# A four-layer cross-attention kernel: small inputs of two layers loaded a layer ahead, and more unread matmuls on TensorE

### What is the reference?

```python
x = layer0(x, ctx, ctx)          # two cross-attentions over 16 heads, then a GELU MLP
x = layer1(x, ctx, float_mask)   # 32 query heads on 8 key heads, then a LayerNorm
# layer 2: 16 heads of 16 over 512 normalised context keys, a boolean mask per key
a = layer_norm(ctx)
scores = einsum('bhtd,bhsd->bhts', heads(x @ Wq.T), heads(a @ Wk.T)) * scale
attn = softmax(where(mask[:, None, None, :], scores, -inf))
x = x + tanh(gate) * (heads_joined(attn @ heads(a @ Wv.T)) @ Wo.T)
# layer 3: 16 heads over 512 context keys and 256 own keys, an integer mask per context key
h = concat([ctx, x], axis=1)
attn = softmax(where(full_mask, einsum('bkhd,bnhd->bhkn', q, kmat) / DH, -inf))
y = attn_out @ out_w + out_b + x
out = gelu(rmsnorm(y) @ mlp_w1 + mlp_b1) @ mlp_w2 + mlp_b2 + x
```

### Which lines change?

Mask, biases, gate and norm rows of layers 2 and 3 get tiles that live through all three layers (KeyInputs) and are loaded on SyncE's queue during layer 1, not at the start of their own layer. The mask row is kept in a tile of 128 partitions, zero but for its first row, so that its matmul contracts over 128 rows and not over one. Jobs ("idle", n) of two unread products follow each score step of layers 2 and 3, and some value jobs change places. Unread products are also put at the end of attention0 (14), ahead of two waits in each MLP, ahead of the two last waits of layers 1 to 3 (5 and 4), and 3 instead of 2 between the first scores of layer 1.

```diff
@@ idle_products
     for _ in range(count):
-        pe.matmul(bank, sh.ctx_hi[:, 0, 0:P], sh.ctx_hi[:, 0, :], start=True, stop=True)
+        last = pe.matmul(bank, sh.ctx_hi[:, 0, 0:P], sh.ctx_hi[:, 0, :], start=True, stop=True)
+    return last
@@ attention0, TensorE
                 learned_out(a)
+            idle_products(pe, sh, sh.one(0), 14)
@@ mlp, TensorE
             if tokens is not None:
+                idle_products(pe, sh, sh.one(3), 14)
                 pe.wait_ge(normed, NT)
...
             last.then_inc(turned, 1)
+            idle_products(pe, sh, sh.one(3), 6)
             pe.wait_ge(h_split, KD)
@@ masked_attention, SyncE
             for G in range(1, NG):
                 load_shift(G)
+                if G < 6:
+                    small2.load(sp, G - 1)
+                    small3.load(sp, G - 1)
@@ masked_attention, TensorE
                 elif n % 2:
-                    idle_products(pe, sh, sh.one(3), 2)
+                    idle_products(pe, sh, sh.one(3), 3)
...
+            idle_products(pe, sh, sh.one(0), 5)
             pe.wait_ge(back_used, NG)
...
+            idle_products(pe, sh, sh.one(0), 4)
             pe.wait_ge(attn_ready, KD)
@@ KeyMasked
         if own_keys:
-            fill = [[ctx(1)], [own(1)], [("sq", 1), ("v", 0)], keys(2, 0, 1), keys(2, 2) + keys(3, 0), keys(3, 1, 2)]
-            self.jobs = [("x",), ctx(0), ("v", 1), own(0), ("q",), ("sq", 0)] + keys(0, 0, 1, 2) + keys(1, 0, 1, 2)
-            after = [("v", 2)]
+            fill = [[ctx(1)], [own(1)], [("sq", 1)], keys(2, 0, 1), keys(2, 2) + keys(3, 0), keys(3, 1, 2)]
+            self.jobs = [("x",), ctx(0), own(0), ("q",), ("v", 0), ("sq", 0)] + keys(0, 0, 1, 2) + keys(1, 0, 1, 2)
+            after = [("v", 1), ("v", 2)]
         else:
-            self.jobs = [ctx(0), ctx(1)] + keys(0, 0, 1) + [("v", 0), ("v", 1), ("x",)] + keys(1, 0, 1) + [("q",), ("sq", 0), ("sq", 1)]
+            self.jobs = [ctx(0), ctx(1)] + keys(0, 0, 1) + [("x",), ("v", 0)] + keys(1, 0, 1) + [("q",), ("v", 1), ("sq", 0), ("sq", 1)]
...
-            self.jobs += fill[n]
+            self.jobs += fill[n] + [("idle", n)]
@@ KeyInputs (new)
+    def load(self, sp, n):
+        if n < len(self.sources):
+            tile, dram = self.sources[n]
+            sp.dma_start(tile[:], dram).then_inc(self.loaded, 16)
@@ Selectors
-        self.mask_column = sb("mask_column", [1, P], FP32R)
+        self.mask_column, self.mask_row = sb("mask_column", [P, P], FP32R), sb("mask_row", [P, S], FP32R)
@@ key_masked_attention, SyncE
-            sp.dma_start(mask_raw[:], mask_dram).then_inc(mask_loaded, 16)
-            if norm_dram is not None:
-                sp.dma_start(norm_rows[:], norm_dram.partition_broadcast(P)).then_inc(norm_loaded, 16)
-            sp.dma_start(cols[:], cols_dram).then_inc(cols_loaded, 16)
-            sp.dma_start(rows[:], rows_dram.partition_broadcast(P)).then_inc(small_loaded, 16)
-            if gated:
-                sp.dma_start(gate[:], gate_dram.partition_broadcast(P)).then_inc(small_loaded, 16)
@@ key_masked_attention, TensorE
+                if x[0] == "idle":
+                    idle_products(pe, sh, bank, 2).then_inc(job_done, 1)
+                    return
...
+            idle_products(pe, sh, sh.one(0), 5)
             pe.wait_ge(back_used, NG)
...
+            idle_products(pe, sh, sh.one(0), 4)
             pe.wait_ge(attn_ready, KD)
```

More of the change, by code:

```diff
@@ L1191, in low, with masked_attention @@
             dve.tensor_tensor(self.mask_parts[:, n + 1, :], whole, upper_half(whole), ALU.subtract).then_inc(self.mask_split, 1)
-def masked_attention(nc, sh, sel, early, context_norm, next_weights):
+def masked_attention(nc, sh, sel, small2, small3, early, context_norm, next_weights):
     NS, NG, HD, KF = NS1, NG1, HD1, KF1
@@ L1617, in __init__ @@
         self.n_job = {x: n for n, x in enumerate(banked)}
-        self.n_act = {x: n + 1 for n, x in enumerate(x for x in banked if x[0] != "v")}
+        self.n_act = {x: n + 1 for n, x in enumerate(x for x in banked if x[0] not in ("v", "idle"))}
         self.n_dve = {x: n + 1 for n, x in enumerate(x for x in banked if x[0] in ("k", "x", "q", "v"))}
@@ L1629, with __init__ @@
 NG = 4
+class KeyInputs:
+    def __init__(self, nc, ctx, semaphore, name, mask, cols, rows, gate=None, norm=None):
+        sb = lambda n, s, d=FP32: ctx.enter_context(nc.sbuf_tensor(name + n, s, d))
+        self.mask_raw, self.cols, self.rows = sb("mask_raw", [1, S], mask.dtype), sb("cols", [P, 4]), sb("rows", [P, 2 * D])
+        self.gate = sb("gate", [P, 1])
+        self.norm_rows = None if norm is None else sb("norm_rows", [P, 2 * D])
+        self.gated = gate is not None
+        self.sources = [(self.mask_raw, mask), (self.cols, cols), (self.rows, rows.partition_broadcast(P))]
+        if gate is not None:
+            self.sources.append((self.gate, gate.partition_broadcast(P)))
+        if norm is not None:
+            self.sources.append((self.norm_rows, norm.partition_broadcast(P)))
+        self.loaded, self.total = semaphore("loaded", name + "in"), 16 * len(self.sources)
+    def load(self, sp, n):
+        if n < len(self.sources):
+            tile, dram = self.sources[n]
+            sp.dma_start(tile[:], dram).then_inc(self.loaded, 16)
 class Selectors:
@@ L1644, in clear @@
         pool.memset(self.mask_column[:].bitcast(FP32), 0.0).then_inc(self.blank, 1)
+        pool.memset(self.mask_row[:].bitcast(FP32), 0.0).then_inc(self.ready, 1)
     def build(self, pool, ident, kind):
@@ L1648, in build @@
             pool.wait_ge(self.blank, 2)
-            pool.memset(self.mask_column[:, ROWS_S - 1:P:64].bitcast(FP32), 1.0).then_inc(self.ready, 1)
+            pool.memset(self.mask_column[0:1, ROWS_S - 1:P:64].bitcast(FP32), 1.0).then_inc(self.ready, 1)
         for r in ((0, 2), (1,), (0, 1), (2,))[kind]:
@@ L1659, in build_columns, with key_masked_attention @@
         dve.tensor_reduce(self.ones_q[:], halves[:, :, ROWS_S - 1:ROWS_S], AX.XY, ALU.add).then_inc(self.columns, 1)
-def key_masked_attention(nc, sh, sel, L, k_src, ready, cols_dram, rows_dram, mask_dram, gate_dram, dest, next_weights, norm_dram=None):
+def key_masked_attention(nc, sh, sel, L, k_src, ready, small, dest, next_weights):
     SK, KT, KU, SU, STEPS, NS, LQT, LQ = L.SK, L.KT, L.KU, L.SU, L.steps, L.NS, L.QT, L.Q
     src_hi, src_lo = k_src
-    gated = gate_dram is not None
+    gated, with_norm = small.gated, small.norm_rows is not None
+    norm_rows, cols, rows, gate, mask_raw = small.norm_rows, small.cols, small.rows, small.gate, small.mask_raw
     SHIFTS = 4 * LQT
@@ L1673, in key_masked_attention @@
         var, root, rstd, newton = (sb(n, [P, XT]) for n in ("var", "root", "rstd", "newton"))
[L1674 to L1677, removed]
         x_t = [sb(f"x_t_{n}", [P, KD, Q], FP32R) for n in ("hi", "lo")]
@@ L1686, in key_masked_attention @@
         attn, av_sb = sb("attn", [P, LQT, D]), sb("av_sb", [P, LQ])
-        mask_row = sb("mask_row", [1, S], FP32R)
-        mask_raw = sb("mask_raw", [1, S], mask_dram.dtype)
+        mask_row = sel.mask_row
         neg_max, neg_parts = sb("neg_max", [P, 2, SHIFTS]), sb("neg_parts", [P, 2, 4, 2])
@@ L1694, in key_masked_attention @@
         attn_hi, attn_lo = (sb(f"attn_{n}", [P, KD, LQ], FP32R) for n in ("hi", "lo"))
-        names = ("norm_loaded stats_done mv_ready var_ready root_ready rstd_steps norm_scaled x_ready cols_loaded small_loaded mask_loaded mask_ready values_blank gate_ready "
+        names = ("stats_done mv_ready var_ready root_ready rstd_steps norm_scaled x_ready mask_ready values_blank gate_ready "
                  "job_done act_done dve_done "
@@ L1701, in key_masked_attention @@
                  "bias_added result_ready")
-        (norm_loaded, stats_done, mv_ready, var_ready, root_ready, rstd_steps, norm_scaled, x_ready, cols_loaded, small_loaded, mask_loaded, mask_ready, values_blank, gate_ready,
+        (stats_done, mv_ready, var_ready, root_ready, rstd_steps, norm_scaled, x_ready, mask_ready, values_blank, gate_ready,
          job_done, act_done, dve_done,
@@ L1707, in key_masked_attention @@
         block = ctx.enter_context(nc.Block())
-        NSM = 1 + gated
         av_bank = sh.one(7)[:, 0:LQ]
@@ L1802, in product @@
                         pe.wait_ge(act_done, L.n_act[before])
-                    else:
+                    elif before[0] != "idle":
                         pe.wait_ge(dve_done, L.n_dve[before])
+                if x[0] == "idle":
+                    idle_products(pe, sh, bank, 2).then_inc(job_done, 1)
+                    return
                 if x[0] == "x":
-                    if norm_dram is not None:
+                    if with_norm:
                         pe.wait_ge(x_ready, XT)
@@ L1924, in back @@
                 last.then_inc(back_done, 1)
-            pe.wait_ge(sel.ready, 13)
+            pe.wait_ge(sel.ready, 14)
             for x in L.jobs:
@@ L1970, in high @@
             def high(x):
```

(27 more changed lines are left out.)

### What did one profiled run look like?

The page is one execution under the profiler, slowest core; times in us unless marked ns, Lnnn a source line. Parts: engine busy times, 40 slices in busy tenths (PEclk is TensorE's granted clock), DMA queues, the critical chain, the costliest instruction groups (busy, mean ns, idle before and its releaser), DMA issues. The chain is left out here.

```text
span 596.6 us, 10996 instructions; the slowest of 8 cores (579.2 to 596.6 us)
## 1 busy us (share of the span) xinstructions
PE 509.9 (85%) x3766; PEld 398.2 (67%) x3766; DVE 383.5 (64%) x1036; ACT 319.8 (54%) x711; POOL 222.1 (37%) x307
## 2 busy tenths in 40 slices
PE   2889999999877799999974879999678996799936
PEld 2767999899766699989863854444454543666626
DVE  3588997779966887867843758883343462334525
ACT  2355656566635767657743346777323376233843
POOL 2174765565511865646850043321200023200430
PEclk9598999999999999999988899999866579759967
DMA  7910022222110021050002254000000100004000
GB/s 225 319 61 36 2 94 102 72 72 71 55 53 1 31 76 39 17 188 1 1 2 76 86 155 104 3 3 4 13 23 0 71 3 3 19 0 142 3 10 10
DMA packets 15595, 33.47 MB, mean 56 GB/s; under 512 B 2578, under 2 KB 7539, under 8 KB 15028
## 3 DMA queue, kind: packets, MB, share of 16 engines
q1 hardware_dynamic: 15540, 32.77, 17.0%
HBM read 29.76 MB, written 0.13 MB: 50 GB/s over the span
## 5 line engine op out<-in xcount | busy, mean ns | idle before, releaser
L417 POOL TENSOR_TENSOR probs<-probs,denom 128x512 f32<-128x512 f32 x64 | 66.8, 1043 | 76.4 <-DVE denom L794 76.1
L410 POOL TENSOR_TENSOR w_lo<-lent,w_hi 128x512 fp32r<-128x512 f32 x32 | 41.3, 1291 | 38.6 <-ACT w_hi L346 22.6
L783 DVE CUSTOM_DVE_ANT_0 junk<-bank,zeros,lk_logit 128x512 bf16<-128x512 f32 x64 | 47.6, 746 | 8.7 <-PE bank L35 4.2
L1525 DVE CUSTOM_DVE_ANT_0 l1masked<-bank,l1mask 128x512 f32<-128x512 f32 x64 | 41.3, 688 | 11.4 <-PE bank L1355 6.7
L667 ACT ACTIVATE probs<-bank,neg_max 128x512 f32<-128x512 f32 x64 | 43.9, 686 | 7.9 <-DVE neg_max L783 7.9
L564 PE MATMUL bank<-ident,probs 128*128 128x128 f32 x256 | 39.2, 276 | 10.2 <-POOL probs L417 10.2
L800 DVE TENSOR_TENSOR pt_lo<-bank,pt_hi 128x512 fp32r<-128x512 f32 x64 | 43.6, 681 | 6.7 <-ACT pt_hi L678 6.6
L678 ACT ACTIVATE pt_hi<-bank 128x512 fp32r<-128x512 f32 x64 | 38.1, 595 | 15.9 <-PE bank L564 15.9
L1470 ACT ACTIVATE l1pt<-bank 128x512 f32<-128x512 f32 x64 | 34.7, 595 | 15.4 <-PE bank L1386 14.8
L564 PEld LDWEIGHTS bank<-ident,probs 128*128 128x128 f32 x256 | 29.8, 141 | 17.8 <-POOL probs L417 13.8
L33 PE MATMUL bank<-pt_hi,v_hi 128*128 128x256 f32 x128 | 38.8, 303 | 0.0
(11 more groups left out here) (418 smaller groups left out, 1614.0 us busy)
## 6 DMA issues: line engine op xcount, KB each, us to landing
lent<-in_kv_dram SPq DMA_DIRECT2D x16, 512.0 KB, 3.4
fcraw<-in_wq_dram SPq DMA_DIRECT2D x10, 256.0 KB, 5.2
lent<-in_lk_dram SPq DMA_DIRECT2D x2, 1024.0 KB, 9.2
wo_raw<-in_wo_dram SPq DMA_DIRECT2D x1, 2048.0 KB, 21.1
wo_raw<-in_wo_dram SPq DMA_DIRECT2D x8, 256.0 KB, 3.6
fcraw<-in_fc_dram SPq DMA_DIRECT2D x2, 1024.0 KB, 7.0
fcraw<-in_l_w_dram SPq DMA_DIRECT2D x2, 1024.0 KB, 4.9
fcraw<-in_mlp_dram SPq DMA_DIRECT2D x2, 1024.0 KB, 6.7
```

Of the source, the lines that this page charges most:

```text
L410: pool.tensor_tensor(w_lo[:, p % 2, at:at + 2], raw, w_hi[:, p % 2, at:at + 2].bitcast(FP32), ALU.subtract).then_inc(w_split, 1)
L417: pool.tensor_tensor(probs[:, g % RING, :], probs[:, g % RING, :], denom[:, at].broadcast_to([P, S]), ALU.mult)\
L783: dve.tensor_tensor_reduce(out=junk[:, g % 2, :], in0=s_bank(g), in1=zeros[:].broadcast_to([P, S]), scale=-SC0, scalar=lk_logit[:, qt, h:h ...
L1525: dve.tensor_tensor_reduce(out=masked[:, n % 2:n % 2 + 1, :], in0=s_bank(n).rearrange("p (c k) -> p c k", c=1), in1=mask[:, qt:qt + 1, :], ...
```

### How long did it take before?

| | us |
|---|---|
| median of 3 runs | 602.48 (601.27 to 628.11) |
| profiled execution: time, and span of its slowest core (core 6) | 598.4, 596.6 |
| TensorE busy in that span | 509.9 (85%) |
| VectorE, ScalarE, GpSimd busy | 383.5, 319.8, 222.1 |
| mean granted TensorE clock, core 6 (all cores: 0.902 to 0.939) | 0.902 |

### What was expected?

TensorE at a halved clock was taken to bound the two key-masked layers. Gains 16.6 + 4.8 + 3 + 4 less 8 for new products gave about 20 us, with allowances 22: 580 us, range 567 to 592.

### Faster or slower?

Change in run time: -4.6%.

| | before | after |
|---|---|---|
| median of 4 runs, us | 601.88 (595.62 to 628.11) | 572.37 (568.48 to 575.58) |
| ratio, 95% interval | | 0.954 (0.944 to 0.964) |
| profiled execution: time, span of the slowest core | 598.4, 596.6 (core 6) | 573.01, 571.2 (core 5) |
| mean granted clock, all cores | 0.902 to 0.939 | 0.959 to 0.980 |

The account below looks back on a forecast made before the run.

Parts of the forecast that it names:

- Busy time times the missing clock as the yield: Layers 2 and 3: TensorE's busy time times the clock not granted is won back, 16.6 us and 4.8 us.
- waits at the start: Layer 2: earlier small inputs take some 1.5 us off TensorE's 3.11 us wait for first keys; layer 3 a like amount.
- The unread products in every step as what holds the clock: Slow stretches of layers 2 and 3: products in every step, deep mask and filled waits keep the clock near full.
- 8 us for all the new products on the path: Cost: two in each of 14 steps, about seven in layer 1; 35 at 0.23 us, 8 us at most.
- the forecast's rate of 0.23 us: Assumed cost of one added unread product at full clock, half of the 0.46 us read before.
- The ends of the layers and the MLPs at 4 us: Layer ends and both MLPs: their waits also cool TensorE; 4 us together, an estimate from the same pattern.
- The other side: Clock falls all the same, added products paid at half speed: about 618 us; slower was given 0.05.

### Why was the prediction right, and where it was not?

The main cause is the one forecast: TensorE ran at 1.2 instead of 2.4 GHz through much of layers 2 and 3 and the MLPs, and now it hardly does. Time at half clock fell from 81 to 10 us over the five stages behind the first attentions (first MLP, layers 1 to 3, last MLP; medians of the eight cores), and the sum of their lengths, the stage sum below, from 265.1 to 239.0 us, by 26.1. The whole kernel gained 29.5 us by the medians, ratio 0.954 (0.944 to 0.964); 22 were forecast, inside the range given. The Trainium skill, page "TensorE: Matmul & The Clock Gate", Part 1, gives these two levels as the cold and the warm state; the trace agrees, with stretches of layer 2 at 0.50 before and 1.00 after.

Four kernels, each with one part of the change more than the one ahead of it, show what gave the 26.1 us (stage sum, layers 2 and 3):

| kernel | stage sum, us | layer 2 | layer 3 |
|---|---|---|---|
| before | 265.1 | 77.5 | 69.8 |
| early inputs and new order of the jobs | 255.2 | 65.7 | 70.2 |
| and the mask product over 128 rows | 242.4 | 61.5 | 61.7 |
| and unread products at ends and waits, one more in layer 1's first scores | 236.7 | 58.8 | 64.3 |
| and two unread products after each score step: the whole change | 239.0 | 62.0 | 63.2 |

So the mask product gave most (12.8 us), then inputs and order (9.9) and the ends (5.7); the products in the score steps cost 2.3. The order in which the parts are put in matters: the ends are worth 9.1 us when they are the only part left out.

**Busy time times the missing clock as the yield (near in sum, in part by luck).** The forecast took TensorE's busy time in slow stretches of the slowest core, times the clock that was missing: 16.6 us for layer 2 and 4.8 for layer 3, and 1.5 each for waits at the start. Without any of the added unread products, whose cost it counted apart, layer 2 fell from 77.5 to 61.5 us and layer 3 from 69.8 to 61.7, by 16.0 and 8.1. The 4.8 came from a single stretch of 10 us, while layer 3 spent 24.0 us at half clock; and some 4.5 us of the gain are no clock at all, as the mask product below shows.

**The unread products in every step as what holds the clock (the step that failed).** The prediction named them first, together with the deeper mask product and the ends, did not weigh the three against each other, and charged 8 us for all the new products on the path. With the products after the score steps alone taken out the kernel took 569.5 us (0.957 of the kernel before, against 0.954 with them); layer 2 fell from 62.0 to 58.8 us and layer 3 rose from 63.2 to 64.3. In layer 2 they saved three cores 3.4 us at half clock and cost every core more than that was worth. In layer 3 they kept the score steps at full clock on all eight cores, where without them five lost it for 3.4 us or more. Added alone to the kernel with early inputs and new order they did hold the clock in the score steps of both layers, yet layer 2 grew from 65.7 to 69.3 us, as the clock then fell later in the layer. Their price, read where the score steps ran at full clock on both sides, is 3.1 us in layer 2 and 1.8 in layer 3, less than the 6.4 that the forecast's rate of 0.23 us gives for these 28. So they are one way to hold the clock, and the change already had two that cost nothing:

- *The order of the jobs*, for which the sum had no term. One value projection now stands between the query projection and the spreading of the queries, where TensorE had idled 1.93 us and the clock then fell on most cores. With the new order alone layer 2's score steps (the first two groups' scores and the stacks made between them) went from 22.9 to 13.6 us, with thin mask products and no added product; with the early inputs alone they stayed at 23.0, and with both they took 16.6, as five cores were at half clock for 6.8 us. The early inputs in turn take away the wait for the first keys, 0.3 to 5.5 us over the cores of the kernel before, and with them the start of layer 2 is short on every core (15.8 to 16.3 us), where with the order alone three cores of eight took 23.1 to 25.3. Layer 3 as a whole gained nothing: with the new order its score steps grew from 21.2 to 25.5 us.
- *The mask product over 128 rows*, which had no term of its own either. Added to inputs and order it took the score steps of layer 2 from 16.6 to 13.0 us and those of layer 3 from 25.5 to 18.5, at full clock on seven cores. Part of that is no clock: two copies and a mask product follow each other in 1.07 us with the one-row product and in 0.70 with the deep one, both at full clock. The starts of the two layers, with about the same time at half clock, and the score steps of cores that ran at full clock either way got some 4.5 us shorter together; the other 8.3 of the 12.8 us are clock. The Trainium skill, page "TensorEngine Tiling (Array Packing)", section "Key Properties", says that a change of tiling mode drains TensorE; the trace agrees in so far as the stream loses 0.37 us at each one-row product among 128-row ones, but that this is such a change no run here shows. With the one-row product put back into the whole change the kernel took 580.4 us and the stage sum rose by 10.7: 3.0 in layer 2, all of it this price, and 7.6 in layer 3. There the start alone got 4.7 us longer, with 10.2 instead of 3.4 us at half clock ahead of its first mask product; what leads to that is open.

**The ends of the layers and the MLPs at 4 us (mis-sized).** With the products at ends and waits taken out of the whole change, the stage sum was 9.1 us longer: 3.1 in the first MLP, 1.2 in the last, and 1.2, 2.2 and 1.4 in layers 1 to 3. The MLPs alone make up the 4 us. In layer 2 most of the rest is in the part behind the score steps (33.1 against 31.7 us, with 6.2 us at half clock against none), in layer 3 too (31.6 against 30.7).

**The other side (clock falls all the same, 618 us).** It did not come, save on two of eight cores: there the part of layer 2 behind the score steps still fell to half clock for 17 and 27 us, and the layer took 5 and 9 us longer. One of the two is the slowest core of the profiled execution. Why the clock falls there on some cores only is open.

The Trainium skill, page "TensorE: Matmul & The Clock Gate", section "Loop structure matters more than you think", ties a cold engine to long waits between matmuls. The trace differs in one point: in the score steps of layer 2 before, TensorE was busy 9.25 of 10 us at a clock of 0.50, its longest wait there 0.9 us, with products of one and of 49 rows among the others. With the one-row products made 128 rows deep the clock held there; whether that is by their rows or by the time that they no longer lose was not separated.

### What carries over to other kernels?

Read the granted clock by stage and count the time at half clock; where TensorE is the limit, half of that time is the most that a change can win by the clock. Before adding unread matmuls, move real ones: an independent projection put into a short wait held the clock at no cost in layer 2, as a mask product padded to 128 rows did in both layers; unread products on top of them cost 3.2 us in one layer and gave back 1.1 in the other. Put the parts of such a change in one after another: here most of the gain came from parts that had no term of their own. Compare stage lengths on all cores, not only the slowest core's span: they agree to a few tenths where the clock does, and show which core drew the bad lot.

### What did the runs show of the hardware that was not expected?

- A matmul over one row was dearer than one over 128 rows in the same stream: 1.07 against 0.70 us for two copies and the mask product, at full clock.
- A fall of the clock can last through busy time: with the early inputs alone layer 2's score steps, behind a 1.93 us wait, ran 20 to 23 us at half clock on all eight cores, and the rise came behind ten unread products, as before.
- The same program on eight cores shows layer 2 in lengths that differ by up to 12.7 us (62.6 to 75.3 with the new order alone) by the clock and the wait for the first keys; where all had the same 3.4 us at half clock, all eight agree within 0.1 us (65.0 to 65.1 in the changed kernel with the one-row mask product put back).
- A granted clock of 0.81, neither of the two levels, appears in three kernels, each time on two neighbouring cores alone: for 159 us of the first attentions with early inputs, new order and the products after the score steps alone, for 41 and 45 us, partly in layer 3, in the changed kernel without those products, and for 7.5 us in the kernel before.
